# A gated block with mixed-expert tiles: gathers, weight staging and the last folds issued in another order

## The chip, the cores and the metric

One core of one Trainium2 chip runs the kernel. The metric is the device time of one launch in microseconds (us). The names used for the engines are those of the profile: PE is the matrix engine (PEld its weight loads), DVE the vector engine, ACT the scalar engine, POOL is GpSimd, SP the engine that issues most plain transfers.

## The reference

`x` is 4 x 512 x 512, the context 4 x 512 x 128, everything in fp32. Two gated residual steps are computed. The first adds a sparse, symmetrised similarity matrix; the second adds a feed-forward layer with one shared expert and the best 2 of 8 routed experts for each of the 2048 tokens.

```
def _L0_xattn_ref(h, adj_raw, Wq, Wk, gamma_raw):      # one matrix per batch
    sim = jnp.einsum('bhnd,bhmd->bnm', Q, K) / (jnp.sqrt(jnp.float32(d)) * H)
    threshold = jax.lax.top_k(sim, k)[0][:, :, -1:]
    A_learned = jax.nn.sigmoid(sim) * (sim >= threshold)
    A_learned = (A_learned + jnp.swapaxes(A_learned, -1, -2)) * 0.5
    return (1.0 - gamma) * adj_raw + gamma * A_learned

def _L0_ffn_ref(hidden_states, router_w, gate_up_w, down_w, shared_gate_w, shared_up_w, shared_down_w):
    shared = jax.nn.silu(x @ shared_gate_w) * (x @ shared_up_w) @ shared_down_w
    top_val, top_idx = jax.lax.top_k(x @ router_w, K)             # K = 2 of E = 8
    probs = jnp.zeros_like(logits).at[jnp.arange(T)[:, None], top_idx].set(jax.nn.sigmoid(top_val))
    xin = probs.T[:, :, None] * x[None]
    gate, up = jnp.split(jnp.einsum('etd,edf->etf', xin, gate_up_w), 2, axis=-1)
    return shared + jnp.einsum('eti,eid->etd', jax.nn.silu(gate) * up, down_w).sum(axis=0)

x = x + jnp.tanh(g_xattn[0]) * _L0_xattn_ref(ctx_512, _layernorm(x, axis=-1), ...)
x = x + jnp.tanh(g_ffn[0]) * _L0_ffn_ref(_layernorm(x, axis=-1), ...)
```

## The kernel before

Every engine has a program of its own, written out step by step; the order in which the steps stand is the order in which the engine runs them, and semaphores are the only link between engines. Nothing is scheduled by a tool.

The feed-forward layer is cut into 50 **jobs**, numbered 0 to 49. A job is a tile of 128 rows. Sixteen are shared tiles (the shared expert, jobs 0 to 7, 12 to 15 and 19 to 22), and 34 are routed tiles t = 0 to 33, whose rows are gathered from a table in memory that `x2_rows` names. From job 23 on, job j is routed tile t = j - 16. Nine routed tiles (t = 9, 12, 15, 18, 21, 24, 27, 30 and 32; jobs 25, 28, 31, 34, 37, 40, 43, 46 and 48) are **mixed**: each holds four groups of 32 rows that belong to four experts.

A routed job runs like this:

- POOL: `gather(t)` (L529) brings its rows into one of four buffers `xg`; later `scatter(t)` (L550) adds the result to the output. Each scatter waits until the scatter before it has landed (L546), since two tiles may hold the same token. A shared tile's result is added by `shared(j)` (L512).
- DVE: `weight_of(t)` (L2020) waits for the gather and picks the routing weight; `gate(j)` multiplies the two halves (L2030 for routed jobs, L2035 for shared ones).
- PE: `turn_rows(t)` (L1263), `up(j)` (L1292; L1288 for a mixed job, L1281 for a shared one), `turn_h(j)` (L1302), `down(j)` (L1327, or L1318 for a mixed job), and for a mixed job `fold(j)` (L1244), which sums rows of the same token into the bank `f_b[0]`. `down(j)` waits until ACT has read the same bank for job j - 2 (L1312).
- ACT: `turned_rows(t)` (L763), `silu_of(j)` (L745), `turned_h(j)` (L754), `y_of(j)` (L772), which writes the result to one of two buffers `y_sb`, and `folded_y(j)` (L787), which writes a fold's result there. `y_of(j)` must wait until the transfer that reads the buffer for job j - 2 has landed: a scatter (L769) or a shared addition (L771). `y_of(20)` thus waits for `scatter(6)`, which is job 18.

The matrices of a mixed job's four experts are copied out of the big weight tiles first: the up matrices by DVE (`stage_up(m, g)`, L2013, 128x2048, four to a mixed job m), the down matrices by ACT (`stage_down(m, g)`, L783). `up` of a mixed job waits for all four of its copies (L1284), a count over all of them.

The routing plan is finished by `read_plan(1)` on DVE (L1971 to L1978), and `gather(9)` is the first gather that waits for it (L522). `find_twins(k)` (L1989, L1990) prepares the folds from what `twin_rows(k)` on PE leaves.

Of the kernel before, what the change touches and what calls it, by code (L numbers as in the profile page):

```python
# [25 lines left out]
def flamingo_gated_block(nc, x, ctx_in, g_xattn, g_ffn, wq, wk, gamma_raw, router_w, gate_up_w, down_w,  # L26
# [3 lines left out]
    E, _, F2 = gate_up_w.shape  # L30
# [80 lines left out]
    with ExitStack() as stack:  # L111
# [357 lines left out]
        def _(pool):  # L469
# [124 lines left out]
            scatter(5)  # L594
            scatter(6)
            shared(19)
            gather(9)
            gather(10)
# [55 lines left out]
        def _(act):  # L654
# [307 lines left out]
            turned_rows(10)  # L962
            y_of(23)
            y_of(24)
            turned_h(25)
            stage_down(0, 1)
# [120 lines left out]
            turned_h(46)  # L1087
            silu_of(47)
# [3 lines left out]
            folded_y(46)  # L1092
            stage_down(8, 0)
            stage_down(8, 1)
            silu_of(48)
            turned_rows(33)
            y_of(47)
            turned_h(48)
            stage_down(8, 2)
            stage_down(8, 3)  # L1100
# [7 lines left out]
        def _(pe):  # L1108
# [533 lines left out]
            turn_h(47)  # L1642
            fold(46)
            up(48)
# [10 lines left out]
        def _(dve):  # L1655
# [560 lines left out]
            place_units()  # L2216
            read_plan(1)
            gate(22)
            stage_up(0, 0)
            stage_up(0, 1)  # L2220
            gate(23)
            stage_up(0, 2)
            stage_up(0, 3)
            gate(24)
            find_twins(0)
            weight_of(9)
            find_twins(1)
            weight_of(10)
            find_twins(2)
            scatter_rows()  # L2230
            gate(25)
            stage_up(1, 0)
            stage_up(1, 1)
            stage_up(1, 2)
            stage_up(1, 3)
            weight_of(11)
            gate(26)
            weight_of(12)
            gate(27)
            weight_of(13)  # L2240
            gate(28)
            stage_up(2, 0)
            stage_up(2, 1)
            stage_up(2, 2)
            stage_up(2, 3)
            weight_of(14)
            gate(29)
            weight_of(15)
            gate(30)
            weight_of(16)  # L2250
            gate(31)
            stage_up(3, 0)
            stage_up(3, 1)
            stage_up(3, 2)
            stage_up(3, 3)
            weight_of(17)
            gate(32)
            weight_of(18)
            gate(33)
            weight_of(19)  # L2260
            gate(34)
            stage_up(4, 0)
            stage_up(4, 1)
            stage_up(4, 2)
            stage_up(4, 3)
            weight_of(20)
            gate(35)
            weight_of(21)
            gate(36)
            weight_of(22)  # L2270
            gate(37)
            stage_up(5, 0)
            stage_up(5, 1)
            stage_up(5, 2)
            stage_up(5, 3)
            weight_of(23)
            gate(38)
            weight_of(24)
            gate(39)
            weight_of(25)  # L2280
            gate(40)
            stage_up(6, 0)
            stage_up(6, 1)
            stage_up(6, 2)
            stage_up(6, 3)
            weight_of(26)
            gate(41)
# [49 lines left out]
```

## Time and profile before

| what | value |
|---|---|
| median of 3 runs | 403.44 us (403.23 to 403.76) |
| the profiled execution's own time | 403.44 us |
| its span in the profile | 401.7 us |
| PE busy | 366.2 us, 91% of the span |
| DVE, ACT, POOL busy | 228.9, 217.0, 133.8 us |

The span leaves out 1.74 us of the profiled execution, which lie around it. All positions in the text are microseconds from the start of the span. A busy engine in the profile is not one at its limit; what sets the end is read from the waits and from the chain of work that ended last.

### The profile page before, as it was taken

What the parts mean: (1) busy time and instruction counts of PE and PEld (TensorE: products, weight loads), DVE (VectorE), ACT (ScalarE), POOL (GpSimd) and SP (SyncE); (2) the same over time, 40 slices, a digit from 0 to 9 for tenths busy, and PEclk for the clock granted to TensorE, in tenths of its full rate; (3) what the DMA queues carried; (4) which work ended last, traced back from release to release, by engine and by line L of the source; (5) the groups of instructions that cost most, each with busy time, mean ns of one, the idle gap of its engine ahead of it and who ended that gap; (6) DMA issues with size and microseconds to landing.
All of it is one profiled execution on the core that took longest, in us unless ns stands there. A gap on an engine that the chain in (4) does not pass through costs nothing.

```text
span 401.7 us, 6555 instructions
## 1 busy us (share of the span) xinstructions
PE 366.2 (91%) x2013; PEld 202.1 (50%) x2015; DVE 228.9 (57%) x819; ACT 217.0 (54%) x422; POOL 133.8 (33%) x114
## 2 busy tenths in 40 slices
PE   8858689889999999999999999999999999998940
PEld 4314478467755688558955344444344444443310
DVE  1899999998998689842636653342515050505000
ACT  3594877484773696254122476455465637463620
POOL 2201121110534331222303353554636455545231
PEclk9977999999999999999999999999999999999995
DMA  7999960184576542367323444535354454544442
GB/s 225 384 387 381 390 236 8 21 242 129 187 133 184 160 79 29 52 151 168 51 32 79 80 66 94 101 58 105 61 101 77 81 100 70 97 76 85 52 49 29
DMA packets 29353, 51.12 MB, mean 127 GB/s; under 512 B 4614, under 2 KB 7942, under 8 KB 29318
## 3 DMA queue, kind: packets, MB, share of 16 engines
q0 software_dynamic: 9920, 22.16, 32.8%
q1 hardware_dynamic: 19110, 28.40, 20.1%
q8 instruction: 17, 0.28, 0.3%
q14 instruction: 18, 0.15, 0.1%
q10 hardware_dynamic: 288, 0.13, 0.1%
HBM read 28.60 MB, written 22.09 MB: 126 GB/s over the span
## 4 chain that ended last, share of the span: by engine, by line
PE 75%; ACT 8%; DMA 6%; DVE 5%; issue 2%; SPq 1%; POOLq 0%; POOL 0%; DVEq 0%; ACTq 0%
PE gate_up L1292 21%; PE down L1327 16%; PE gate_up L1281 14%; PE gate_up L1288 7%; PE turned_x L1263 4%; PE down L1318 4%; DMA out_dram<-y_sb,tmp 2%; ACT junk L674 2%; PE front L1244 2%; PE turned_h L1302 2%; DMA xs<-in_x_dram 2%; DMA out_dram<-y_sb,idx 2%; PE front L1155 1%; ACT x L711 1%; ACT sim L669 1%
## 5 line engine op out<-in xcount | busy, mean ns | idle before, releaser
L1292 PE MATMUL gate_up<-w_gu,xT 128*128 x200 | 89.9, 593 | 0.8 <-DVE hT L2035 0.7
L550 POOL DMA_INDIRECT out_dram<-y_sb,idx x25 | 49.3, 1971 | 74.4 <-DMA out_dram<-y_sb,tmp 26.9
L1281 PE MATMUL gate_up<-xT,w_shgu 128*128 128x128 f32 x512 | 59.9, 276 | 2.5 <-issue 1.9
L2030 DVE SCALAR_TENSOR_TENSOR h<-gate_up,p_t,silu 128x256 f32<-128x256 f32 x34 | 16.4, 482 | 79.7 <-ACT silu L745 70.7
L1281 PEld LDWEIGHTS gate_up<-xT,w_shgu 128*128 128x128 f32 x512 | 58.6, 192 | 4.4 <-issue 4.1
L772 ACT ACTIVATE y_sb<-down,gates 128x512 f32<-128x512 f32 x50 | 34.3, 687 | 43.0 <-PE down L1327 28.4
L1292 PEld LDWEIGHTS gate_up<-w_gu,xT 128*128 128x128 f32 x200 | 36.3, 190 | 39.2 <-issue 39.1
L529 POOL DMA_INDIRECT xg<-x_rows,idx x34 | 40.3, 1184 | 36.3 <-DMA x_rows<-payl 15.4
L1327 PE MATMUL down<-w_dn,hT 128*128 x100 | 47.2, 596 | 0.0
L745 ACT ACTIVATE silu<-gate_up,p_t 128x256 f32<-128x256 f32 x34 | 16.1, 474 | 49.0 <-PE gate_up L1292 31.6
L2013 DVE COPY sim<-w_gu 128x2048 f32 x36 | 41.9, 1223 | 0.3 <-issue 0.2
L674 ACT ACTIVATE junk<-sim,probe 128x512 int8<-128x512 f32 x44 | 31.2, 713 | 13.4 <-DVE probe L1711 9.8
L783 ACT COPY xs<-w_dn 128x1024 f32 x36 | 36.0, 1045 | 0.6 <-issue 0.3
L1288 PE MATMUL gate_up<-sim,xT 128*32 128x512 f32 x288 | 32.8, 595 | 0.0
L763 ACT COPY xT<-turned_x 128x512 f32<-128x512 f32 x34 | 19.9, 586 | 20.7 <-PE turned_x L1263 19.9
L1327 PE MATMUL down<-w_shdn,hT 128*128 128x512 f32 x64 | 30.3, 599 | 0.0
L512 POOL DMA_DIRECT2D out_dram<-y_sb x16 | 15.1, 989 | 42.2 <-ACT y_sb L772 42.1
L1263 PEld LDWEIGHTS turned_x<-ident,xg 128*128 128x128 f32 x136 | 16.0, 141 | 20.1 <-issue 19.9
L550 POOL DMA_INDIRECT out_dram<-y_sb,tmp x9 | 14.2, 1577 | 34.1 <-DVE p_junk L2020 22.5
L1327 PEld LDWEIGHTS down<-w_dn,hT 128*128 128x128 f32 x100 | 17.2, 190 | 13.3 <-issue 13.3
L2020 DVE SCALAR_TENSOR_TENSOR p_junk<-xg,oh_e 128x8 f32<-128x8 f32 x34 | 5.4, 161 | 31.2 <-DMA xg<-x_rows,idx 31.0
L1263 PE MATMUL turned_x<-ident,xg 128*128 128x128 f32 x136 | 21.0, 277 | 1.2 <-ACT xT L763 0.8
(222 smaller groups left out, 506.3 us busy)
## 6 DMA issues: line engine op xcount, KB each, us to landing
w_gu<-in_L_ffn_gate_up_w_dram SPq DMA_DIRECT2D x8, 1024.0 KB, 11.9
xs<-in_x_dram SPq DMA_DIRECT2D x4, 1024.0 KB, 7.2
w_dn<-in_L_ffn_down_w_dram SPq DMA_DIRECT2D x8, 512.0 KB, 11.1
out_dram<-xs SPq DMA_DIRECT2D x4, 1024.0 KB, 6.3
x_rows<-x SPq DMA_DIRECT2D x4, 1024.0 KB, 4.9
out_dram<-y_sb POOLq DMA_DIRECT2D x16, 256.0 KB, 4.5
w_gu<-in_ctx_dram SPq DMA_DIRECT2D x4, 256.0 KB, 5.5
xg<-x_rows,idx POOLq DMA_INDIRECT x34, 4.1
```

Source lines behind the costliest of these rows:

```text
L529: G.indirect_dma_start(out=xg[:, t % XG, :], out_offset=None, in_=x2_rows[0:2 * N, :] if t < EARLY else x2_rows[:, :], in_offset=bass.Indi ...
L550: G.indirect_dma_start(out=out[0:2 * N, :] if t < EARLY else out[:, :], out_offset=bass.IndirectOffsetOnAxis(ap=rows, axis=0), in_=y_sb[:, ...
L674: ins = A.activation(junk[:, i - SHARE[b]], sim[:, b, i], ACT.Sign, scale=-1.0, bias=probe[:, k, i:i + 1], accum_out=sgn[:, k, i:i + 1])
L763: A.copy(xT[:, x_slot(j)], x_b[:, :].rearrange("p (c t) -> p c t", c=DC)).then_inc(xt_done, 1)
L772: A.activation(y_sb[:, j % 2], y_b[j % 2][:, :], ACT.Copy, scale=gates[:, 1:2]).then_inc(y_done, 1)
L783: A.copy(unit_dn[:, g], w_dn[:, bass.ds(e * (IC * D), IC * D)]).then_inc(dn_staged, 1)
L1263: mm = TE.transpose(x_b[:, c * P:(c + 1) * P], xg[:, t % XG, c * P:(c + 1) * P], ident[:, :])
L1281: mm = TE.matmul(g_b[j % 2][:, f * P:(f + 1) * P], w_shgu[:, c, f * P:(f + 1) * P], xT[:, x_slot(j), c], start=(c == 0), stop=(c == DC - 1))
L1288: mm = TE.matmul(g_b[j % 2][at, :], xT[:, x_slot(j), c, at], unit_gu[:, r, c * F2:(c + 1) * F2], start=(c == 0), stop=(c == DC - 1))
L1292: mm = TE.matmul(g_b[j % 2][:, :], xT[:, x_slot(j), c], w_gu[:, bass.ds(experts[n] * (DC * F2) + c * F2, F2)], start=(c == 0), stop=(c == ...
L1327: mm = TE.matmul(y_b[j % 2][:, :], hT[:, j % 2, c], w, start=(c == 0), stop=(c == IC - 1))
L2013: V.tensor_copy(unit_gu[:, g], w_gu[:, bass.ds(e * (DC * F2), DC * F2)]).then_inc(gu_staged, 1)
```

## The change

Nothing that is computed changes. Steps move to other places of their engine's program, and one copy moves from DVE to ACT.

```diff
@@ POOL @@
             scatter(4)
             scatter(5)
+            gather(9)
+            gather(10)
             scatter(6)
             shared(19)
-            gather(9)
-            gather(10)
             shared(20)
@@ ACT @@
+            def stage_up_here(m, g):
+                act.wait_ge(gu_ps, job_of("M", MIXED[m - 1]) + 1)
+                e = act.value_load(etab_u[0:1, 4 * m + g:4 * m + g + 1], min_val=0, max_val=E - 1)
+                A.copy(unit_gu[:, g], w_gu[:, bass.ds(e * (DC * F2), DC * F2)]).then_inc(gu_staged, 1)
...
             turned_rows(10)
+            stage_down(0, 1)
             y_of(23)
             y_of(24)
             turned_h(25)
-            stage_down(0, 1)
             stage_down(0, 2)
...
             turned_h(46)
+            stage_up_here(8, 3)
             silu_of(47)
             turned_rows(32)
             y_of(46)
             turned_h(47)
-            folded_y(46)
             stage_down(8, 0)
             stage_down(8, 1)
+            stage_down(8, 2)
+            stage_down(8, 3)
             silu_of(48)
             turned_rows(33)
+            folded_y(46)
             y_of(47)
             turned_h(48)
-            stage_down(8, 2)
-            stage_down(8, 3)
@@ PE @@
             turn_h(47)
+            up(48)
             fold(46)
-            up(48)
             turn_rows(33)
@@ DVE @@
+            gate(22)
             read_plan(1)
-            gate(22)
             stage_up(0, 0)
+            gate(23)
             stage_up(0, 1)
-            gate(23)
             stage_up(0, 2)
-            stage_up(0, 3)
             gate(24)
             find_twins(0)
+            stage_up(0, 3)
             weight_of(9)
...
             gate(28)
+            weight_of(14)
             stage_up(2, 0)
             stage_up(2, 1)
+            gate(29)
+            weight_of(15)
             stage_up(2, 2)
             stage_up(2, 3)
-            weight_of(14)
-            gate(29)
-            weight_of(15)
             gate(30)
...
+            weight_of(32)
             stage_up(8, 0)
             stage_up(8, 1)
-            stage_up(8, 2)
-            stage_up(8, 3)
-            weight_of(32)
             gate(47)
             weight_of(33)
+            stage_up(8, 2)
             gate(48)
             gate(49)
```

The piece around `gate(28)` repeats for each mixed tile from unit 2 to unit 7; unit 1 is split in the same way around `gate(26)`.

POOL, where shared tile jobs end and the gathers of the second plan begin. L550 is a scatter, L529 a gather, L512 a shared addition. Before:

```order
L550 DMA out_dram<-y_sb,idx 1024x512 x3
L512 DMA out_dram<-y_sb 128x512
L529 DMA xg<-x2_rows,idx 128x520 x2
L512 DMA out_dram<-y_sb 128x512 x3
L529 DMA xg<-x2_rows,idx 128x520
```

Now:

```order
L550 DMA out_dram<-y_sb,idx 1024x512 x2
L529 DMA xg<-x2_rows,idx 128x520 x2
L550 DMA out_dram<-y_sb,idx 1024x512
L512 DMA out_dram<-y_sb 128x512 x4
L529 DMA xg<-x2_rows,idx 128x520
```

The third scatter of the row, `scatter(6)`, and the addition of job 19 now stand behind the two gathers.

DVE, from the end of the routing plan to the first twins. L1971 to L1978 are `read_plan(1)` (six instructions), L2035 is `gate(22)`, L2013 a staging copy, L2030 `gate(23)` and `gate(24)`, L1989 the first of `find_twins(0)`. Before:

```order
L1978 TENSOR_TENSOR oh_e<-front1,iota 128x200
L2035 TENSOR_TENSOR hT<-gate_up0,silu 128x256
L2009 TENSOR_LOAD tmp
L2013 ISA
L2013 COPY sim<-w_gu 128x2048
L2013 ISA
L2013 COPY sim<-w_gu 128x2048
L2030 SCALAR_TENSOR_TENSOR h<-gate_up1,p_t,silu 128x256
```

Now (the same lines have numbers that are 6 higher):

```order
L2041 TENSOR_TENSOR hT<-gate_up0,silu 128x256
L1977 TENSOR_SCALAR unused<-front1,cols 128x25
L1978 SCALAR_TENSOR_TENSOR idx<-front1,unused 128x25
L1979 CAST etab<-front1 1x16
L1981 SCALAR_TENSOR_TENSOR tmp<-front1,unused 128x9
L1983 CAST tmp<-front1 1x36
L1984 TENSOR_TENSOR oh_e<-front1,iota 128x200
L2015 TENSOR_LOAD tmp
L2019 ISA
L2019 COPY sim<-w_gu 128x2048
L2036 SCALAR_TENSOR_TENSOR h<-gate_up1,p_t,silu 128x256
```

The plan is read behind `gate(22)`, one copy stands ahead of `gate(23)` instead of two, and the fourth copy has moved behind the eight instructions of `find_twins(0)`.

PE and DVE at the end, around `up(48)`, the last mixed job. PE before, from `down(46)`:

```order
L1318 MATMUL down0<-xs,hT 32x512 x8
L1302 MATMUL turned_h<-ident,h 128x128 x2
L1244 MATMUL front0<-y_sb,x2 128x512
L1288 MATMUL gate_up0<-sim,xT 32x512 x16
L1254 TENSOR_LOAD etab
```

PE now:

```order
L1324 MATMUL down0<-xs,hT 32x512 x8
L1308 MATMUL turned_h<-ident,h 128x128 x2
L1294 MATMUL gate_up0<-sim,xT 32x512 x16
L1250 MATMUL front0<-y_sb,x2 128x512
L1260 TENSOR_LOAD etab
```

DVE now, from `weight_of(32)` on (L2026; before, four copies stood ahead of it and none behind):

```order
L2026 SCALAR_TENSOR_TENSOR p_junk,p_t<-xg,oh_e 128x8
L2015 TENSOR_LOAD tmp
L2019 ISA
L2019 COPY sim<-w_gu 128x2048
L2019 ISA
L2019 COPY sim<-w_gu 128x2048
L2036 SCALAR_TENSOR_TENSOR h<-gate_up1,p_t,silu 128x256
L2026 SCALAR_TENSOR_TENSOR p_junk,p_t<-xg,oh_e 128x8
L2019 ISA
L2019 COPY sim<-w_gu 128x2048
L2036 SCALAR_TENSOR_TENSOR h<-gate_up0,p_t,silu 128x256
```

`up(48)` has moved ahead of `fold(46)`, and the last copy that DVE makes for it stands behind `weight_of(33)`, which waits for `gather(33)`.

## Rows read from the trace of the kernel before

**Rows 1.** Chain that ended last, time, length, what: the scatter of tile 28.

```profile
363.20 6.65 DMA out_dram<-y_sb,idx
```

**Rows 2.** Windows: stretch, then busy time of PE, PEld, DVE, ACT, POOL; clock, DMA.

```profile
249.86:268.72 18.86, 18.86 (x93) 8.04 (x92) 6.53 (x14) 10.36 (x17) 9.53 (x7) 1.00 0.46 85
```

**Rows 3.** Timeline of PE: start, length, work, in brackets idle time before and releaser.

```profile
222.90 3.64 PE L1288 MATMUL gate_up<-sim,xT 128*32 128x512 f32 x32
230.95 0.44 PE L1302 MATMUL turned_h<-ident,h 128*128 128x128 f32 x2 [0.16 <-DVE h L2030]
...
370.67 1.12 PE L1244 MATMUL front<-y_sb,x 128*128 128x512 f32 x2 [1.16 <-ACT y_sb L772]
371.73 3.64 PE L1288 MATMUL gate_up<-sim,xT 128*32 128x512 f32 x32
```

**Rows 4.** Timeline of POOL: scatter 6, gathers 9 and 10.

```profile
197.13 1.54 POOL L550 DMA_INDIRECT out_dram<-y_sb,idx  x1 [4.22 <-DMA out_dram<-y_sb,idx]
...
211.88 1.06 POOL L529 DMA_INDIRECT xg<-x_rows,idx  x1 [5.21 <-DVE oh_e L1978]
213.25 1.38 POOL L529 DMA_INDIRECT xg<-x_rows,idx  x1 [0.30 <-issue]
```

**Rows 5.** Timeline of DVE: plan, gate 22, two copies, gate 24, weight 9.

```profile
210.62 0.25 DVE L1971 TENSOR_SCALAR unused<-front,cols 128x25 f32<-128x25 f32 x1 [3.45 <-PE front L1226]
...
212.62 0.42 DVE L2035 TENSOR_TENSOR hT<-gate_up,silu 128x256 f32<-128x256 f32 x1 [1.01 <-PE down L1327]
213.24 2.41 DVE L2013 COPY sim<-w_gu 128x2048 f32 x2 [0.20 <-issue]
...
220.58 0.48 DVE L2030 SCALAR_TENSOR_TENSOR h<-gate_up,p_t,silu 128x256 f32<-128x256 f32 x1 [2.27 <-ACT silu L745]
...
223.10 0.16 DVE L2020 SCALAR_TENSOR_TENSOR p_junk<-xg,oh_e 128x8 f32<-128x8 f32 x1
```

**Rows 6.** Timeline of ACT: y of job 20, h of job 23.

```profile
213.50 0.68 ACT L772 ACTIVATE y_sb<-down,gates 128x512 f32<-128x512 f32 x1
219.80 0.37 ACT L754 COPY hT<-turned_h 128x256 f32<-128x256 f32 x1 [5.62 <-PE down L1327]
```

**Rows 7.** Line L550, all scatters: from the start of the issue to landing.

```profile
DMA to landing us min/median/max: 4.6/4.9/7.0
```

**Rows 8.** Line L529, all gathers: the same.

```profile
DMA to landing us min/median/max: 3.3/4.1/4.9
```

**Rows 9.** Timeline of DVE in the steady stretch: weight 15, gate 30.

```profile
257.01 0.17 DVE L2020 SCALAR_TENSOR_TENSOR p_junk<-xg,oh_e 128x8 f32<-128x8 f32 x1 [2.28 <-DMA xg<-x_rows,idx]
...
260.35 0.48 DVE L2030 SCALAR_TENSOR_TENSOR h<-gate_up,p_t,silu 128x256 f32<-128x256 f32 x1 [3.16 <-ACT silu L745]
```

**Rows 10.** Timeline of POOL at the end: scatter 28, gather 33, scatters 29, 30.

```profile
363.20 3.49 POOL L550 DMA_INDIRECT out_dram<-y_sb,idx  x1 [2.57 <-DMA out_dram<-y_sb,tmp]
366.99 1.02 POOL L529 DMA_INDIRECT xg<-x_rows,idx  x1 [0.30 <-issue]
370.62 1.58 POOL L550 DMA_INDIRECT out_dram<-y_sb,idx  x1 [2.60 <-ACT y_sb L772]
376.16 1.55 POOL L550 DMA_INDIRECT out_dram<-y_sb,tmp  x1 [3.97 <-DMA out_dram<-y_sb,idx]
```

**Rows 11.** Timeline of DVE at the end: copies of unit 8, weight 33.

```profile
361.96 4.64 DVE L2013 COPY sim<-w_gu 128x2048 f32 x4
...
371.83 0.17 DVE L2020 SCALAR_TENSOR_TENSOR p_junk<-xg,oh_e 128x8 f32<-128x8 f32 x1 [3.95 <-DMA xg<-x_rows,idx]
```

**Rows 12.** Timeline of ACT at the end: silu 47, folded y 46, rows 33.

```profile
366.89 0.47 ACT L745 ACTIVATE silu<-gate_up,p_t 128x256 f32<-128x256 f32 x1 [2.70 <-PE gate_up L1292]
371.83 0.59 ACT L787 COPY y_sb<-front 128x512 f32<-128x512 f32 x1 [0.95 <-PE front L1244]
...
375.99 0.59 ACT L763 COPY xT<-turned_x 128x512 f32<-128x512 f32 x1
```

More of the change, by code:

```diff
@@ L2228, in _ @@
             weight_of(10)
-            find_twins(2)
-            scatter_rows()
             gate(25)
             stage_up(1, 0)
+            find_twins(2)
             stage_up(1, 1)
+            weight_of(11)
+            scatter_rows()
+            gate(26)
+            weight_of(12)
             stage_up(1, 2)
             stage_up(1, 3)
-            weight_of(11)
-            gate(26)
-            weight_of(12)
             gate(27)
@@ L2251, in _ @@
             gate(31)
+            weight_of(17)
             stage_up(3, 0)
             stage_up(3, 1)
+            gate(32)
+            weight_of(18)
             stage_up(3, 2)
             stage_up(3, 3)
-            weight_of(17)
-            gate(32)
-            weight_of(18)
             gate(33)
@@ L2261, in _ @@
             gate(34)
+            weight_of(20)
             stage_up(4, 0)
             stage_up(4, 1)
+            gate(35)
+            weight_of(21)
             stage_up(4, 2)
             stage_up(4, 3)
-            weight_of(20)
-            gate(35)
-            weight_of(21)
             gate(36)
@@ L2271, in _ @@
             gate(37)
+            weight_of(23)
             stage_up(5, 0)
             stage_up(5, 1)
+            gate(38)
+            weight_of(24)
             stage_up(5, 2)
             stage_up(5, 3)
-            weight_of(23)
-            gate(38)
-            weight_of(24)
             gate(39)
@@ L2281, in _ @@
             gate(40)
+            weight_of(26)
             stage_up(6, 0)
             stage_up(6, 1)
+            gate(41)
+            weight_of(27)
             stage_up(6, 2)
             stage_up(6, 3)
-            weight_of(26)
-            gate(41)
-            weight_of(27)
             gate(42)
@@ L2291, in _ @@
             gate(43)
+            weight_of(29)
             stage_up(7, 0)
             stage_up(7, 1)
+            gate(44)
+            weight_of(30)
             stage_up(7, 2)
             stage_up(7, 3)
-            weight_of(29)
-            gate(44)
-            weight_of(30)
             gate(45)
```

## The prediction

> **What bounds the kernel now.** I read the chain of work that ended last first, from its end backwards. Its last 45 us hang on scatters: tile 28's takes 6.65 us from 363.20 to its landing at 369.85 [rows 1]. Then I read the windows for the long stretch of routed jobs. In a stretch of three jobs, 18.86 us, PE is busy 18.86 us at full clock [rows 2]; six such stretches from 231.00 to 344.16 read alike. So between about 231 and 369.5 PE is the bound, and a change there can only lose. Idle time of PE that something could win lies at the two ends: 0.16 us before 230.95, 1.16 us before the fold at 370.67 [rows 3]. From 370.62 on the end is set by scatters, each waiting for the landing of the one before: scatter 29 starts 0.77 us after 369.85, scatter 30 at 376.16, and three more follow [rows 10]. What to see there is that POOL is idle before them, though the results are ready.
>
> Two places decide, since the change delays something in each: the start of the routed stretch (211 to 231) and the tail (from 363).
>
> **The change part by part.**
>
> *Gathers 9 and 10 ahead of scatter 6.* Before, scatter 6 was issued at 197.13 and gather 9 at 211.88, 1.26 us after `read_plan(1)` began at 210.62 [rows 4, 5]. POOL runs in order, so scatter 6, the addition of job 19 and those of 20 to 22 now queue behind gather 9's wait for the plan. The plan itself comes later: on DVE it stands behind `gate(22)`, which runs at 212.62 and ends at 213.04 [rows 5]. The plan's first instruction then starts at 213.04, gather 9 at 213.04 + 1.26 = 214.30. Issuing a gather took 1.06 us alone and 1.38 beside a copy of DVE [rows 4, 5]; a copy now lies beside each, so 214.30 + 1.38 + 0.30 + 1.38 + 0.30 = 217.66 for scatter 6. It lands 4.9 us later in the median, 4.6 at least [rows 7]; I take 5.2, as its issue begins beside a copy: 222.9.
>
> Who waits: `y_of(20)` needs that landing. It ran at 213.50 [rows 6]. Behind it in ACT's queue are `turned_h(23)`, which ran at 219.80 [rows 6], and `silu_of(24)`. Now `y_of(20)` runs at 222.9 and `turned_h(23)` 0.6 later, at 223.5. The cover was 219.80 - 213.50 = 6.3 us, and the delay of 9.4 us is longer than that.
>
> *The fourth copy behind the twins.* From `turned_h(23)` at 219.80 to the end of `find_twins(0)` at 223.10, where the next instruction starts [rows 5, 6], there are 3.3 us, through `silu_of(24)` and `gate(24)` at 220.58. The same steps now end at 223.5 + 3.3 = 226.8. Only then does the fourth copy run, 1.2 us (2.41 for two, [rows 5]): 228.0, and with 0.1 for the hand-over `up(25)` can start at 228.1. It started at 222.90 [rows 3]. The cost is 5.2 us. Had the POOL order been left alone, the copy would have ended at 223.10 + 1.2, about 224.4 for `up(25)`, a cost of 1.5. The additions of 19 to 22 come late too, but `y_of(22)` would wait to about 228 only, and `down(24)`, which needs it, stands on PE behind `up(25)` (3.64 us, [rows 3]) and `down(23)`. Against this the 0.16 us before `turn_h(25)` go: `gate(25)` no longer has `find_twins(2)` and `scatter_rows` ahead of it. **Start: +5.0 us.** `gate(23)` comes after one copy instead of two and `gate(22)` is untouched; neither had PE waiting.
>
> *The split of the copies in units 1 to 7.* DVE waits for gather 14, copies two, then for gather 15 (257.01), copies two until about 259.5, and `gate(30)` has its silu only at 260.35 [rows 9]. So the second pair fits with 0.9 us to spare, and `up(31)` comes behind that gate on PE only after `up(30)`, `fold(28)`, `down(29)` and `turn_h(30)`. PE is full there before and after: zero, and nothing to win. `stage_down(0, 1)` one place earlier: zero, ACT stands idle for the down product there.
>
> *The tail.* All times here are those of before; the start's 5.0 us come on top. One copy goes to ACT between `turned_h(46)` and `silu_of(47)`. ACT stood idle 2.70 us before 366.89 [rows 12], and a copy of half as many columns takes it about 1 us, so 2 us fit: zero. DVE now makes two copies after `weight_of(32)`, then `gate(47)`, then `weight_of(33)`, which needs gather 33, then the last copy. Gather 33 was issued at 366.99, behind scatter 28's issue of 3.49 us, and landed at 371.83 [rows 10, 11]. With two copies beside scatter 28 instead of four (4.64 us, [rows 11]) its issue should take some 2.3 us, between 1.58 and 3.49 [rows 10]; gather 33 is issued at 363.2 + 2.3 + 0.3 = 365.8 and lands 4.1 (median, [rows 8]) to 4.8 us later, say at 370.1. The copy then takes 1.2 us and its hand-over 0.2: `up(48)` at 371.5. It started at 371.73, behind the fold [rows 3]. So moving it ahead wins nothing like a fold's time, as its last matrix isn't there.
>
> `fold(46)` now stands behind `up(48)`. `turned_rows(33)` came 375.99 - 371.73 = 4.3 us after `up(48)`'s start [rows 3, 12]; the fold lies between, 0.9 us of PE, and `folded_y(46)` follows with 0.5 + 0.6. Scatter 30 starts 0.8 us behind that: 371.5 + 4.3 + 0.9 + 1.1 + 0.8 = 378.6. It started at 376.16, 5.54 after scatter 29 [rows 10], while `folded_y(46)` had been ready at 372.4 [rows 12]. From scatter 30 on each waits for the last, so all of it reaches the end. Scatter 28 landing earlier helps only scatter 29. **Tail: +2.4 us.** If the last copy were there in time, `up(48)` could start at 369.5, and scatter 30 at 376.6: +0.4. If gather 33 lands no earlier than before, `up(48)` starts at 373.3: +4.2.
>
> **Sum.** 401.7 + 5.0 + 2.4 = 409.1 of span, and 1.74 around it: 410.8. The profiled execution has the median's time, 403.44.
>
> **What the page says of copies and issues.** Scatter 28's issue ended at 366.69, just after the four copies at 366.60 [rows 10, 11]; gather 10's ended at 214.63 in the middle of two copies that ran to 215.65 [rows 4, 5]. The Trainium skill, page SBUF — State Buffer, section Who interferes with whom, states that a DVE copy in a two-port mode holds the port it shares with GpSimd for the whole instruction and that the other side blocks until then. Taken strictly, that rule gives the late start below; the row of gather 10 speaks against the strongest form of it.
>
> **The rivals.**
>
> *Late start* (12%). Issues are held off until the copies beside them end, as scatter 28's row suggests. Then gather 9 is issued after the first copy (215.5 + 1.1), gather 10 after the two behind `gate(23)` (218.3 + 1.1), scatter 6 at 219.7, landing 224.6: 1.7 us more, 412.5. Against it: gather 10's 1.38 us.
>
> *Cheap tail* (14%). Gather 33 lands soon enough, or fold and copies overlap better: 410.8 - 2.0 = 408.8. It needs scatter 28 and gather 33 issued without delay, at 1.58 and 1.02.
>
> *Cheap start* (7%). Scatter 6's landing holds up nothing, because ACT reaches `turned_h(23)` in time; only the fourth copy's 1.5 us stay: 403.44 + 1.5 + 2.4 = 407.3. It needs a landing by 219.1, 3.8 us sooner than I reckon.
>
> *Late pairs* (6%). In each of the eight units from 1 on the second pair of copies pushes a gate behind its silu. It decides once a gather lands 0.9 us later than in [rows 9]; at 0.5 us a unit, 4 us: 414.8. For: a gather may take 4.9 us [rows 8]. Against: past the gate there are another 2 us before PE needs it.
>
> *Faster* (5%), the other side. The copies no longer lie over scatter 28's issue, it lands 1.3 us sooner, `y_of(46)` and so PE's 1.16 us wait [rows 3] go, `up(48)` runs in that hole, and scatter 30 starts when scatter 29 has landed. The end comes 1.3 us sooner, 402.1. It decides only if scatter 6 lands by 219.1, the fourth copy ends by 222.9 and gather 33 by 368.3, all three.
>
> The forecast itself has the other 56%.
>
> **How the numbers follow.** The start's bounds: gathers issued at 1.06 and a landing after 4.6 give 5.2 - 1.3, so 3.9; issues of 1.7 and a landing after 5.8 give 6.5. The tail's are 0.4 and 4.2. Together 407.7 to 414.1; both ends at once are unlikely, and the cheap start adds 407.3. I take 407.0 to 413.6 for 8 in 10. A difference under 0.2%, 0.8 us, is about what a measurement of this kernel cannot tell from none. Faster has 4%, the same 1% (the faster case falling short), slower 95%.
>
> **What would show it.** In the trace of after: scatter 6 issued near 217.7, ACT's `y_of(20)` waiting for a DMA until near 222.9, PE idle twice before `up(25)` (in front of `down(22)` and of `up(25)`) and `up(25)` near 228.1; PE again without a gap, 18.86 us for three jobs; then PE idle some 2 us before `up(48)`, released by DVE's copy, and scatter 30 released by `folded_y(46)` with scatter 29 landed 3 us before. It is wrong if scatter 6 lands before 219, if the stretches are longer than 18.86 us, or if scatter 30 follows scatter 29's landing directly.

## The result, and the profile after

| what | before | after |
|---|---|---|
| median, range | 403.37 us (403.23 to 403.76) | 413.48 us (411.94 to 414.79) |
| ratio, 95% interval | | 1.0248 [1.0206, 1.0289] |
| profiled execution, its span | 403.44, 401.7 us | 415.18, 413.4 us |
| PE busy | 366.2 us | 371.2 us |

The changed kernel is 10.1 us slower; 410.8 was forecast, with 407.0 to 413.6 as the range, so 413.48 lies inside it by 0.12 us. All ratios leave out runs in a slower state, of which there were two: 415.03 us of k4_copy_order below, and one of the kernel before measured beside it. The profiled execution lies 1.7 us above its median, and its span is 11.7 us longer than before. Where they went is read from four marks in both traces: the start of `up(24)`, the start of `up(25)`, the issue of scatter 30, and the end. As everything moves, only distances between marks are compared; the forecast's column is worked out from the prediction's own positions with `up(24)` of before at 213.18 (its row is shown below); its `up(25)` is at 228.1 and its `up(48)` at 371.5 + 5.0 = 376.5.

| distance | before | forecast | after | after less before |
|---|---|---|---|---|
| start to `up(24)` | 213.18 | 213.18 | 215.35 | +2.17 |
| `up(24)` to `up(25)` | 9.72 | 14.92 | 15.83 | +6.11 |
| `up(25)` to `up(48)` | 148.83 | 148.4 | 148.65 | -0.18 |
| `up(48)` to scatter 30 | 4.43 | 7.1 | 8.70 | +4.27 |
| scatter 30 to the end | 25.54 | 25.5 | 24.87 | -0.67 |

The first line is time ahead of the changed steps. It is treated with the experiments, since kernels with the same order there differ by as much. In the chain of work that ended last the shares by engine have moved from 75% PE and 6% DMA to these:

```profile
PE 65%; DMA 10%; issue 8%; DVE 7%; ACT 6%; POOL 1%; SPq 1%; POOLq 1%; DVEq 0%; ACTq 0%
```

**The start, in the order of the prediction's steps.** First DVE's timeline after (start, length, work, in brackets idle time and releaser), against [rows 5]: `gate(22)`, then one copy behind the plan, two more, `gate(24)`, and the fourth copy.

```profile
214.79 0.42 DVE L2041 TENSOR_TENSOR hT<-gate_up,silu 128x256 f32<-128x256 f32 x1 [5.42 <-PE down L1333]
...
216.65 1.23 DVE L2019 COPY sim<-w_gu 128x2048 f32 x1 [0.55 <-DVE oh_e L1984]
...
218.19 2.35 DVE L2019 COPY sim<-w_gu 128x2048 f32 x2
227.30 0.48 DVE L2036 SCALAR_TENSOR_TENSOR h<-gate_up,p_t,silu 128x256 f32<-128x256 f32 x1 [6.76 <-ACT silu L745]
...
229.82 1.22 DVE L2019 COPY sim<-w_gu 128x2048 f32 x1
```

POOL's timeline after, against [rows 4]: gathers 9 and 10, scatter 6.

```profile
216.37 1.62 POOL L529 DMA_INDIRECT xg<-x_rows,idx  x1 [21.27 <-DVE oh_e L1984]
218.30 2.36 POOL L529 DMA_INDIRECT xg<-x_rows,idx  x1 [0.30 <-issue]
220.96 1.62 POOL L550 DMA_INDIRECT out_dram<-y_sb,idx  x1 [0.30 <-issue]
```

ACT's timeline after, against [rows 6]: `y_of(20)` and `turned_h(23)`.

```profile
225.94 0.69 ACT L772 ACTIVATE y_sb<-down,gates 128x512 f32<-128x512 f32 x1 [10.17 <-DMA out_dram<-y_sb,idx]
226.53 0.36 ACT L754 COPY hT<-turned_h 128x256 f32<-128x256 f32 x1
```

PE's timeline, first of the kernel before, `up(24)`; then of after, `up(24)`, `down(21)`, `down(22)`, `up(25)`, against [rows 3].

```profile
213.18 3.69 PE L1292 MATMUL gate_up<-w_gu,xT 128*128 x8 [0.70 <-DVE hT L2035]
```

```profile
215.35 3.70 PE L1298 MATMUL gate_up<-w_gu,xT 128*128 x8 [0.68 <-DVE hT L2041]
...
220.00 1.88 PE L1333 MATMUL down<-w_shdn,hT 128*128 128x512 f32 x4
...
226.77 3.50 PE L1333 MATMUL down<-w_shdn,hT 128*128 128x512 f32 x4 [3.57 <-ACT y_sb L772]
...
231.18 3.64 PE L1294 MATMUL gate_up<-sim,xT 128*32 128x512 f32 x32 [0.54 <-DVE sim L2019]
```

One chain runs through all four engines. The plan behind `gate(22)` holds the gathers, their issues take 1.62 and 2.36 us, scatter 6 stands behind them, its transfer lands 4.9 us after 220.96, `y_of(20)` waited 10.17 us for it, and from there `turned_h(23)`, `silu_of(24)`, `gate(24)`, the twins and the last copy take `up(25)` to 231.18. PE is idle ahead of `down(22)` and of `up(25)`, the two places foretold.

**The middle and the clock.** Windows of the kernel after, columns as in [rows 2]: three jobs of the steady stretch, then two stretches at the lower clock.

```profile
240.00:258.86 18.86, 18.86 (x94) 8.04 (x93) 4.67 (x12) 12.25 (x20) 8.83 (x7) 1.00 0.46 85
227.00:230.40 3.40, 3.40 (x6) 1.18 (x5) 3.10 (x14) 2.42 (x4) 1.70 (x2) 0.51 0.61 83
...
380.64:384.05 3.41, 3.41 (x20) 1.08 (x16) 0.00 (x0) 1.31 (x2) 0.00 (x0) 0.50 0.45 71
```

The middle is as it was: 18.86 us of PE in 18.86 us. New in these two places is the granted clock of 0.50, which is the lower level, 1.2 GHz, behind each of PE's two long pauses. `down(22)` took 3.50 us instead of the 1.88 that four products of the same shape, `down(21)`, take at 220.00. `up(48)` has it too.

**The tail.** PE's timeline after, against [rows 3]: `up(48)` and the fold behind it.

```profile
379.83 5.34 PE L1294 MATMUL gate_up<-sim,xT 128*32 128x512 f32 x32 [2.43 <-DVE sim L2019]
385.10 1.13 PE L1250 MATMUL front<-y_sb,x 128*128 128x512 f32 x2
```

POOL's timeline after, against [rows 10]: scatter 28, gather 33, scatters 29 and 30; then DVE's, the two copies beside scatter 28, `weight_of(33)` and the last copy, against [rows 11]; and ACT's, the copy that it took over and `silu_of(47)`.

```profile
371.16 2.41 POOL L550 DMA_INDIRECT out_dram<-y_sb,idx  x1 [2.64 <-DMA out_dram<-y_sb,tmp]
373.87 1.63 POOL L529 DMA_INDIRECT xg<-x_rows,idx  x1 [0.31 <-issue]
377.57 2.19 POOL L550 DMA_INDIRECT out_dram<-y_sb,idx  x1 [2.07 <-DMA out_dram<-y_sb,idx]
388.53 1.56 POOL L550 DMA_INDIRECT out_dram<-y_sb,tmp  x1 [8.76 <-ACT y_sb L787]
```

```profile
372.25 2.36 DVE L2019 COPY sim<-w_gu 128x2048 f32 x2 [0.32 <-issue]
...
378.15 0.17 DVE L2026 SCALAR_TENSOR_TENSOR p_junk<-xg,oh_e 128x8 f32<-128x8 f32 x1 [2.38 <-DMA xg<-x_rows,idx]
...
378.27 1.42 DVE L2019 COPY sim<-w_gu 128x2048 f32 x1
```

```profile
371.97 1.91 ACT L792 COPY sim<-w_gu 128x2048 f32 x1
374.78 0.47 ACT L745 ACTIVATE silu<-gate_up,p_t 128x256 f32<-128x256 f32 x1 [0.90 <-PE gate_up L1298]
```

Scatter 30 was let go by the scatter before it in [rows 10] and is now let go by ACT's `folded_y(46)`, 8.76 us after POOL fell idle. `up(48)` waited 2.43 us for the copy that stands behind gather 33, and then took 5.34 us instead of 3.64.

### The profile page after: what moved, and what is told of

Same layout as the page of the kernel before. It is cut to its first block, busy times and chain, and to the rows that moved or that the text cites. A ratio compares the mean times of both kernels' runs of the same rounds, so it can differ in the third digit from the quotient of the medians.

```text
span 413.4 us, 6558 instructions
## 1 busy us (share of the span) xinstructions
PE 371.2 (90%) x2013; PEld 205.1 (50%) x2015; DVE 229.5 (56%) x818; ACT 218.9 (53%) x423; POOL 140.9 (34%) x114
## 4 chain that ended last, share of the span: by engine, by line
PE 65%; DMA 10%; issue 8%; DVE 7%; ACT 6%; POOL 1%; SPq 1%; POOLq 1%; DVEq 0%; ACTq 0%
PE gate_up L1298 17%; PE down L1333 13%; PE gate_up L1287 12%; PE gate_up L1294 7%; DMA out_dram<-y_sb,tmp 3%; PE turned_x L1269 3%; PE down L1324 3%; DMA out_dram<-y_sb,idx 2%; DMA xs<-in_x_dram 2%; PE front L1250 2%; PE turned_h L1308 2%; PE front L1171 1%; PE front L1161 1%; ACT junk L674 1%; DMA xg<-x_rows,idx 1%
## 5 line engine op out<-in xcount | busy, mean ns | idle before, releaser
L550 POOL DMA_INDIRECT out_dram<-y_sb,idx x25 | 50.3, 2012 | 68.5 <-DMA out_dram<-y_sb,tmp 26.6
L529 POOL DMA_INDIRECT xg<-x_rows,idx x34 | 46.5, 1367 | 52.4 <-DVE oh_e L1984 21.3
L1287 PE MATMUL gate_up<-xT,w_shgu 128*128 128x128 f32 x512 | 61.5, 281 | 2.2 <-issue 1.9
L1287 PEld LDWEIGHTS gate_up<-xT,w_shgu 128*128 128x128 f32 x512 | 60.2, 196 | 4.2 <-issue 3.9
L1294 PE MATMUL gate_up<-sim,xT 128*32 128x512 f32 x288 | 34.5, 621 | 3.0 <-DVE sim L2019 3.0
L1333 PE MATMUL down<-w_shdn,hT 128*128 128x512 f32 x64 | 31.9, 627 | 3.6 <-ACT y_sb L772 3.6
L512 POOL DMA_DIRECT2D out_dram<-y_sb x16 | 16.1, 1050 | 35.9 <-ACT y_sb L772 35.9
L2026 DVE SCALAR_TENSOR_TENSOR p_junk<-xg,oh_e 128x8 f32<-128x8 f32 x34 | 5.6, 165 | 37.9 <-DMA xg<-x_rows,idx 37.7
L550 POOL DMA_INDIRECT out_dram<-y_sb,tmp x9 | 14.2, 1578 | 34.8 <-DVE p_junk L2026 15.6
```

The costliest lines, as they stand in the source:

```text
L529: G.indirect_dma_start(out=xg[:, t % XG, :], out_offset=None, in_=x2_rows[0:2 * N, :] if t < EARLY else x2_rows[:, :], in_offset=bass.Indi ...
L550: G.indirect_dma_start(out=out[0:2 * N, :] if t < EARLY else out[:, :], out_offset=bass.IndirectOffsetOnAxis(ap=rows, axis=0), in_=y_sb[:, ...
L1287: mm = TE.matmul(g_b[j % 2][:, f * P:(f + 1) * P], w_shgu[:, c, f * P:(f + 1) * P], xT[:, x_slot(j), c], start=(c == 0), stop=(c == DC - 1))
L1294: mm = TE.matmul(g_b[j % 2][at, :], xT[:, x_slot(j), c, at], unit_gu[:, r, c * F2:(c + 1) * F2], start=(c == 0), stop=(c == DC - 1))
L1333: mm = TE.matmul(y_b[j % 2][:, :], hT[:, j % 2, c], w, start=(c == 0), stop=(c == IC - 1))
```

## The experiments

The theory after the result: the start costs about 6 us because two delays add up on one chain (gathers in front of scatter 6; plan and fourth copy late on DVE), the tail costs 2.5 us by the copy behind `weight_of(33)`, and 1.7 us more by the low clock on `up(48)`. Rivals: POOL's order alone does the start; the fold behind `up(48)` does the tail; the split copies of the middle cost something; the stretches at the lower clock have nothing to do with the pauses.

All results in one table. S30 is the issue of scatter 30. Ratios are to the kernel before, measured beside each.

| kernel | `up(24)` at | `up(24)` to `up(25)` | `up(25)` to S30 | `up(48)` took | ratio [95%] |
|---|---|---|---|---|---|
| before | 213.18 | 9.72 | 153.26 | 3.64 | 1 |
| after | 215.35 | 15.83 | 157.35 | 5.34 | 1.0248 [1.0206, 1.0289] |
| k1_gathers_first | 212.31 | 10.80 | 153.54 | 3.64 | 1.0032 [1.0015, 1.005] |
| k2_gathers_back | 214.55 | 11.29 | 155.73 | 3.64 | 1.0096 [1.0061, 1.0132] |
| k3_tail_back | 214.24 | 15.81 | 153.79 | 3.64 | 1.015 [1.0118, 1.0182] |
| k4_copy_order | 214.59 | 11.28 | 153.41 | 3.64 | 1.0055 [1.0033, 1.0077] |
| k5_plan_first | 215.47 | 12.88 | 157.17 | 5.27 | 1.0195 [1.0173, 1.0218] |
| k6_copy_ahead | 213.66 | 15.93 | 153.14 | 3.64 | 1.0149 [1.0124, 1.0175] |
| k7_filled | 213.38 | 15.77 | 155.75 | 3.64 | 1.0197 [1.0174, 1.022] |
| k8_tail_mixed | 214.60 | 9.73 | 152.37 | 3.64 | 0.997 [0.9954, 0.9987] |
| k9_fold_sooner | 213.21 | 9.72 | 152.51 | 3.64 | 0.9943 [0.9921, 0.9966] |
| k10_changed_again | 215.27 | 15.91 | 157.38 | 5.21 | 1.0215 [1.0174, 1.0256] |
| k11_middle_only | 214.41 | 9.72 | 153.09 | 3.64 | 1.0001 [0.9983, 1.0019] |

**The start: POOL's order alone.** The kernel before with the two gathers ahead of scatter 6.

```diff
@@ POOL, against before @@
+            gather(9)
+            gather(10)
             scatter(6)
             shared(19)
-            gather(9)
-            gather(10)
```

> The kernel before, with only the order on POOL changed: gathers 9 and 10 ahead of scatter 6 and the addition of job 19. My theory: the plan is still ready at 211.6, so gather 9 goes at 211.9, scatter 6 at 214.9 and lands near 220.3; y_of(20), turned_h(23) and y_of(21) shift by about 1.2 to 2 us, and up(25) waits for turned_rows(9), some 0.9 us later than 222.90: 404.3 us. The rival, that moving the gathers ahead costs the whole of the start by itself and the DVE order nothing, wants about 409. A second rival, that the order on POOL is free, wants 403.4.

ACT's timeline of k1_gathers_first, `y_of(20)`; and PE's, `down(22)` and `up(25)`:

```profile
219.72 0.69 ACT L772 ACTIVATE y_sb<-down,gates 128x512 f32<-128x512 f32 x1 [6.99 <-DMA out_dram<-y_sb,idx]
```

```profile
220.55 1.95 PE L1327 MATMUL down<-w_shdn,hT 128*128 128x512 f32 x4 [0.39 <-ACT y_sb L772]
...
223.11 3.64 PE L1288 MATMUL gate_up<-sim,xT 128*32 128x512 f32 x32 [0.39 <-issue]
```

It costs 10.80 - 9.72 = 1.08 us, and 0.32% in the timing, 1.3 us. Scatter 6 landed at 219.63, and `turned_h(23)` came 8.0 us after `up(24)`, before 6.6. The 1.4 us of that reach `up(25)` as 1.08: it starts when ACT has turned the rows of tile 9, at 223.01. POOL's order alone is not the start's price.

**The start: DVE's order alone, and the change with POOL's order undone.**

```diff
@@ DVE, against before: k4_copy_order @@
+            gate(22)
             read_plan(1)
-            gate(22)
             stage_up(0, 0)
+            gate(23)
             stage_up(0, 1)
-            gate(23)
             stage_up(0, 2)
-            stage_up(0, 3)
             gate(24)
             find_twins(0)
+            stage_up(0, 3)
```

> The kernel before, with only DVE's first stretch changed: gate(22) ahead of the plan, one copy ahead of gate(23), the fourth copy behind find_twins(0). My theory: up(25) waits for that copy and starts near 224.4 instead of 222.90, the rest as before: 404.9 us. The later plan alone holds nothing up, since scatter 6 is long out. The rival, that the later plan delays the gathers and through them PE, wants 406 or more; the rival that the copy is hidden wants 403.4.

```diff
@@ POOL, against after: k2_gathers_back @@
-            gather(9)
-            gather(10)
             scatter(6)
             shared(19)
+            gather(9)
+            gather(10)
```

> The changed kernel with POOL's order put back. My theory: scatter 6 lands near 200 again and the start costs only the copy behind the twins, 1.5 us, so up(25) starts near 224.4; the tail costs what it did, about 3.5 us with its slow clock: 408.3 us. If the order on POOL were not the cause of the start's loss, the time would stay near 413.

PE's timeline of k4_copy_order, `up(25)`:

```profile
225.87 3.64 PE L1288 MATMUL gate_up<-sim,xT 128*32 128x512 f32 x32 [1.49 <-DVE sim L2013]
```

Both give the same start, +1.56 and +1.57, where the prediction put 1.5 for the fourth copy alone. The one wait left is the copy's. The plan is as late here as in the changed kernel and costs nothing by itself, since scatter 6 is out long before. So 1.08 + 1.56 = 2.64 us for the parts, but 6.11 together: the later plan and POOL's order use up one cover, the 6.3 us between `y_of(20)` and `turned_h(23)` of before.

**Which step joins them.** The changed kernel with the plan ahead of `gate(22)`, as before.

```diff
@@ DVE, against after @@
-            gate(22)
             read_plan(1)
+            gate(22)
```

> The changed kernel with read_plan(1) ahead of gate(22) again, everything else as changed. My theory after the first four runs: the two orders cost 1.1 and 1.6 us alone and 6.1 together because the later plan moves both gather issues under DVE's copies (1.62 and 2.36 us instead of 1.06 and 1.38) and scatter 6 behind them. With the plan first, scatter 6 lands near 220 (7 us after up(24) starts) and up(25) waits for the copy behind the twins, 12.4 us after up(24) starts (9.72 in the kernel before, 15.83 in the changed one): 3.4 us less than the changed kernel. The rival, that the two costs simply come from POOL's and the copy's place and the plan's place is free, wants the changed kernel's time.

POOL's timeline of k5_plan_first, gathers 9 and 10, scatter 6; and PE's, `up(25)`:

```profile
214.16 1.05 POOL L529 DMA_INDIRECT xg<-x_rows,idx  x1 [18.97 <-DVE oh_e L1984]
215.51 1.38 POOL L529 DMA_INDIRECT xg<-x_rows,idx  x1 [0.30 <-issue]
217.19 2.60 POOL L550 DMA_INDIRECT out_dram<-y_sb,idx  x1 [0.30 <-issue]
```

```profile
228.35 3.64 PE L1294 MATMUL gate_up<-sim,xT 128*32 128x512 f32 x32 [2.24 <-DVE sim L2019]
```

This one swap takes the start from +6.11 to 12.88 - 9.72 = +3.16 us. Counted from `up(24)`, gather 9 is issued 1.31 us before it instead of 1.02 after it (2.3 us), and the two issues take 1.05 and 1.38 instead of 1.62 and 2.36 (1.6 us); scatter 6 gives some of this back with a longer issue of its own. It lands at 7.55 after `up(24)` instead of 10.51. With the gathers in front of scatter 6 the plan's place is worth 2.95 us. The medians show less of it, 1.0195 against 1.0248 and, for the changed kernel run again (below), 1.0215: that one's runs spread over 411.0 to 415.3 us, k5's over 0.14, and why isn't shown.

**The tail undone.** The changed kernel with the last steps of PE, ACT and DVE as before.

```diff
@@ PE, against after @@
-            up(48)
             fold(46)
+            up(48)
@@ DVE @@
-            weight_of(32)
             stage_up(8, 0)
             stage_up(8, 1)
+            stage_up(8, 2)
+            stage_up(8, 3)
+            weight_of(32)
             gate(47)
             weight_of(33)
-            stage_up(8, 2)
```

> The changed kernel with the tail (up(48), fold(46), the copies of unit 8) put back on PE, ACT and DVE. My theory: the start keeps its 6 us, the split of the middle copies costs nothing, scatter 30 again follows scatter 29's landing: 409.5 us. The rival, that the whole loss lies at the start and the tail is hidden behind the scatters, wants 412 to 413.

PE's timeline of k3_tail_back, `down(22)` and `up(25)`:

```profile
225.64 3.75 PE L1332 MATMUL down<-w_shdn,hT 128*128 128x512 f32 x4 [3.55 <-ACT y_sb L772]
...
230.05 4.50 PE L1293 MATMUL gate_up<-sim,xT 128*32 128x512 f32 x32 [0.23 <-DVE sim L2018]
```

The tail's loss is gone (153.79, and 0.5 of it is a new thing: here the low clock reached `up(25)`, 4.50 us instead of 3.64). The start's stays: 6.09 by the trace, 6.6 with that 0.5, and 1.5% in the timing is 6.1 us. k2, in turn, keeps the tail without the low clock: 155.73 - 153.26 = 2.47 us, and with the start's 1.57 makes 4.0; measured 0.96%, 3.9 us.

**The copy or the fold.** The changed kernel with the last copy ahead of `weight_of(33)`; the fold stays behind `up(48)`.

```diff
@@ DVE, against after @@
             gate(47)
-            weight_of(33)
             stage_up(8, 2)
+            weight_of(33)
             gate(48)
```

> The changed kernel with the last staging copy ahead of weight_of(33) on DVE. My theory: up(48) no longer waits for gather 33's landing and starts without PE's pause, scatter 30 follows 0.4 us later than in the kernel before instead of 2.5, and the slow clock behind the pause (1.7 us in the changed kernel's trace) cannot come: 2 to 4 us less than the changed kernel. The rival, that up(48) standing ahead of the fold is what costs, wants 1 us less at most.

PE's timeline of k6_copy_ahead, `up(48)`; POOL's, scatters 29 and 30:

```profile
375.72 3.64 PE L1294 MATMUL gate_up<-sim,xT 128*32 128x512 f32 x32
```

```profile
376.12 1.58 POOL L550 DMA_INDIRECT out_dram<-y_sb,idx  x1 [2.09 <-DMA out_dram<-y_sb,idx]
382.73 1.56 POOL L550 DMA_INDIRECT out_dram<-y_sb,tmp  x1 [5.03 <-ACT y_sb L787]
```

`up(48)` starts without a pause, and `up(25)` to scatter 30 is 153.14, 0.1 less than before. The copy's place behind gather 33 is what costs 2.5 us. The order of fold and `up(48)` isn't free, though: scatter 30 waits for `folded_y(46)` and starts 6.61 us after scatter 29, before 5.54 [rows 10]. The 0.1 is what is left of that and of a gain, as scatter 29 starts 146.53 us after `up(25)` instead of 147.72, behind a shorter issue of scatter 28. k8_tail_mixed below has the same copies with the fold ahead and the last steps of ACT as before, and its way to scatter 30 is 152.37, 0.8 us shorter than here.

**Is the clock a cause?** The changed kernel once more, and the changed kernel with products that nobody reads put into the two pauses of PE, 15 ahead of `down(22)` and 10 ahead of `up(48)`.

```diff
@@ PE, against after: k7_filled @@
+            pe.wait_ge(h_ready, 24)
+            keep(g_b[1], 15)
             down(22)
...
             turn_h(47)
+            pe.wait_ge(twins_done, 3)
+            keep(f_b[1], 10)
             up(48)
```

> The changed kernel with matrix products that nobody reads (15 ahead of down(22), 10 ahead of up(48), each 128x512 in bf16) in PE's two pauses. They leave every wait where it is. My theory: the pauses before down(22) and up(48) are what PE's clock falls behind; filled, up(48) takes 3.64 us again instead of 5.34, and the time is 0 to 1.7 us less, 1 us in the mean, as one of two traces with that pause had the slow stretch. The start stays at 15.8 us from up(24) to up(25), since DVE's copy sets it and not PE's clock. The rival, that the slow stretches have nothing to do with the pauses, wants no change.

k10_changed_again is the changed kernel itself.

> The changed kernel once more, for its time beside the others of this call and for a second trace. My theory: 15.8 us from up(24) to up(25) and a pause of 2.4 us before up(48) again; 7.0 us from up(48) to scatter 30 if no slow clock falls on it, 8.7 if one does; the start of up(24) lies anywhere between 212.3 and 215.5, as in the nine traces so far, since nothing ahead of it is changed. 411 to 413.5 us.

PE's timelines, of k7_filled, of k10_changed_again and of k2_gathers_back:

```profile
221.08 3.43 PE L1127 MATMUL gate_up<-ones 128*128 128x512 bf16 x15
224.74 1.96 PE L1337 MATMUL down<-w_shdn,hT 128*128 128x512 f32 x4 [0.23 <-ACT y_sb L772]
...
229.15 3.64 PE L1298 MATMUL gate_up<-sim,xT 128*32 128x512 f32 x32 [2.24 <-DVE sim L2027]
...
375.19 2.34 PE L1127 MATMUL front<-ones 128*128 128x512 bf16 x10
377.89 3.64 PE L1298 MATMUL gate_up<-sim,xT 128*32 128x512 f32 x32 [0.36 <-DVE sim L2027]
```

```profile
379.99 5.21 PE L1294 MATMUL gate_up<-sim,xT 128*32 128x512 f32 x32 [2.60 <-DVE sim L2019]
```

```profile
374.56 3.64 PE L1294 MATMUL gate_up<-sim,xT 128*32 128x512 f32 x32 [2.52 <-DVE sim L2019]
```

Two answers. At the tail the clock has a price: with the pause filled `up(48)` takes 3.64 us and `up(25)` to scatter 30 is 155.75, 1.6 us less than in after. The 2.49 us that it stays above before are the wait alone. At the start it has none: `down(22)` is 1.5 us shorter, `up(25)` waits 2.24 us instead of 0.54 for the same copy, and the distance is 15.77 instead of 15.83. But the low clock isn't certain: of the changed tail's four unfilled traces three have it after pauses of 2.43, 2.31 and 2.60 us, and k2 does not after 2.52. The timing says as much more weakly, 1.0197 against 1.0215 and 1.0248 with intervals that touch.

**The middle alone.** The kernel before with units 1 to 7 split as in the change.

```diff
@@ DVE, against before, units 2 to 7 alike @@
             gate(28)
+            weight_of(14)
             stage_up(2, 0)
             stage_up(2, 1)
+            gate(29)
+            weight_of(15)
             stage_up(2, 2)
             stage_up(2, 3)
-            weight_of(14)
-            gate(29)
-            weight_of(15)
```

> The kernel before with only the copies of units 1 to 7 split and their weights placed as changed. My theory: PE is full there, the second pair of copies fits before the next gate: the time of before within 0.3 us. The rival, that pairs of copies push a gate behind its silu, wants 0.5 us and more for each of seven units, 407 us.

Windows of k11_middle_only:

```profile
48.39:51.80 3.41, 3.41 (x18) 3.41 (x18) 3.20 (x16) 3.41 (x8) 1.01 (x1) 0.50 0.75 292
240.00:258.86 18.86, 18.86 (x94) 8.04 (x93) 6.37 (x14) 10.36 (x19) 10.12 (x6) 1.00 0.48 85
```

1.0001: the middle is worth nothing. It also bears on the 2.17 us ahead of `up(24)`: the program there is that of before, and yet `up(24)` starts at 214.41, while k6 and k7, with the changed order, have 213.66 and 213.38. Over the 13 traces it starts between 212.31 and 215.47. The six traces with a low-clock stretch that begins between 47.8 and 49.6 us (after, k2, k4, k5, k10, k11) have 214.41 to 215.47, the other seven 212.31 to 214.60. What decides whether the stretch comes is open, and the two groups overlap; the change is not needed for it. Part of the profiled execution's 11.7 us is therefore no price of the change, which fits the median's 10.1.

**A version that is slightly faster.** The kernel before, with one copy of unit 8 moved to ACT and the third left ahead of `weight_of(33)`; the fold stays ahead of `up(48)`.

```diff
@@ ACT, against before: k8_tail_mixed @@
             turned_h(46)
+            stage_up_here(8, 3)
             silu_of(47)
@@ DVE @@
+            weight_of(32)
             stage_up(8, 0)
             stage_up(8, 1)
-            stage_up(8, 2)
-            stage_up(8, 3)
-            weight_of(32)
             gate(47)
+            stage_up(8, 2)
             weight_of(33)
```

> The kernel before with only unit 8's copies changed: one on ACT ahead of silu_of(47), two on DVE behind weight_of(32), one behind gate(47) and ahead of weight_of(33); fold(46) stays ahead of up(48). My theory: scatter 28's issue takes 2.4 us instead of 3.5, it lands 1 us sooner, y_of(46) and the fold don't wait, and scatters 29 to 33 and the end come about 0.9 us sooner: 0.2% less than the kernel before. The rival, that the issue under the copies hides behind the landing anyway, wants the time of before.

k9_fold_sooner adds one swap on ACT.

```diff
@@ ACT, against k8_tail_mixed: k9_fold_sooner @@
-            turned_rows(30)
             folded_y(43)
+            turned_rows(30)
```

> The run with unit 8's copies spread (k8_tail_mixed) and, on ACT, folded_y(43) ahead of turned_rows(30). My theory: the end hangs on scatters 27 to 33 in a row, and scatter 27 is started by folded_y(43), not by scatter 26's landing (2.1 us earlier in the kernel before). Moved one step ahead, it starts scatter 27 about 0.5 us sooner, and the end comes 0.5 us sooner than in k8_tail_mixed; PE's up(46) still has its rows in time. The rival, that PE sets scatter 28 and after, wants the time of k8_tail_mixed.

POOL's timeline of k8_tail_mixed, scatters 27 and 28; PE's, the fold and `up(48)`; POOL's of k9_fold_sooner, scatter 27:

```profile
359.14 1.60 POOL L550 DMA_INDIRECT out_dram<-y_sb,tmp  x1 [4.14 <-DVE p_junk L2026]
...
364.75 2.36 POOL L550 DMA_INDIRECT out_dram<-y_sb,idx  x1 [2.70 <-DMA out_dram<-y_sb,tmp]
```

```profile
371.38 1.12 PE L1250 MATMUL front<-y_sb,x 128*128 128x512 f32 x2 [0.44 <-ACT y_sb L772]
372.43 3.64 PE L1294 MATMUL gate_up<-sim,xT 128*32 128x512 f32 x32
```

```profile
357.81 1.60 POOL L550 DMA_INDIRECT out_dram<-y_sb,tmp  x1 [3.19 <-issue]
```

k8 shortens scatter 28's issue from 3.49 us [rows 10] to 2.36, the pause ahead of the fold from 1.16 [rows 3] to 0.44, and the way from `up(25)` to scatter 30 by 0.9 us. It is faster than the kernel before by 0.3%, with an interval that ends short of 1. k9 was to bring scatter 27 forward and did not: from `up(24)` it starts after 144.60 us, in k8 after 144.54. `folded_y(43)` did end 0.9 us sooner, but scatter 27 then waited for the landing of scatter 26, which had itself started 1.0 us later than in k8, behind an issue of scatter 25 of 3.42 us instead of 2.65. Its time is the best measured, 402.06 us, 0.9943 [0.9921, 0.9966], but what it has over k8 isn't found in the traces, and the two intervals overlap. Both gains are small; both kernels have lower medians than the two of this case.

## Why the prediction came out as it did

- **The direction and the chain: right.** Scatter 6 behind the gathers, `y_of(20)` behind its landing, the fourth copy behind the twins, the copy of unit 8 behind gather 33 and scatter 30 behind `folded_y(46)` all stand in the trace, with PE idle at the places named.
- **Start, +5.0: 6.1 measured; the term of the gathers' issues was too small.** Gather 9 came 1.02 us after `up(24)`, 1.12 foretold. The two issues were put at 1.38 us each and took 1.62 and 2.36, together 1.2 us more. The landing was 4.9 us after the issue, not 5.2, and from it to `up(25)` went 5.3 instead of 5.2. Sum: +0.9 against the forecast's 14.92, nearly all of it the issues.
- **The late start as a rival** put scatter 6 at 6.5 us behind `up(24)`, the forecast at 4.5; it was 5.6, midway. Both issues did end just after a copy's end: gather 9's at 217.99 with the copy's at 217.88, gather 10's at 220.66 with the second copy's at 220.54. The Trainium skill, page SBUF — State Buffer, section Who interferes with whom, says that a two-port copy of DVE keeps GpSimd off the shared port for the whole instruction; these rows agree with it for a single copy. What I had taken for the exception, gather 10 of before that ended at 214.63 [rows 4], fits too: the first of its two copies must have ended near 213.24 + 1.2 = 214.44. It looks as if an issue can get through between two copies, and so "until the copies end" was too strict and 1.38 too mild. Why gather 10 of before took 1.38 us and that of after 2.36, each beside two copies, is not shown.
- **The fourth copy alone, 1.5: right** (1.56 and 1.57). That the late plan and the gathers in front of scatter 6 use up the same cover of `y_of(20)` was in the working, and the runs bear it out: 1.08 and 1.56 alone, 6.11 together.
- **Middle, zero: right** (1.0001), and `stage_down(0, 1)` with it: k2 has it moved and k4 has not, and their starts are 11.29 and 11.28.
- **One copy on ACT, zero: right.** It took 1.91 us, where the prediction reckoned about 1 for half the columns and so 2, and it fitted, as `silu_of(47)` went on waiting for PE (0.90 us idle).
- **Tail, +2.4: right as a wait, short by the clock.** `up(25)` to `up(48)` was 148.65 (148.4 foretold); from `up(48)` to scatter 30 k2 and k7 have 7.01 (7.1). In after it is 8.70. The sum priced `up(48)` at 3.64 us whatever came ahead of it, though it foretold a pause of some 2 us right there. That missing term is 1.7 us. "If the last copy were there in time" was put at +0.4; k6, which has it there, came out at -0.1.
- **The end:** scatter 30 to the end took 0.7 us less; the eleven others have 24.92 to 25.36 there, so before's 25.54 is the longest of all. No change was foretold there, and no cause is shown.
- **The rest of the miss.** 413.48 - 410.8 = 2.7 us; 0.9 of the start and 1.7 of the clock make 2.6. The fit is closer than the traces allow: in the one of after the span is 4.3 us above the forecast's 409.1, 2.2 of it ahead of `up(24)`.
- **That the time fell inside the range is in part luck.** The start's 6.1 us lie under its upper bound of 6.5, which had longer issues in it. The tail's upper bound, +4.2, was for a gather 33 that lands late. The tail did cost 4.1 us, but 1.7 of it by the clock, which no bound contained. k10, the same kernel again, had a median of 413.65 us, outside the range, with the kernel before at 404.19 beside it. The late start's 412.5 is nearer to 413.48 than 410.8 is, though it has no clock in it either.
- **Cheap tail and cheap start.** The first needed issues of 1.58 and 1.02 us for scatter 28 and gather 33, which took 2.41 and 1.63. The second needed scatter 6 to land 5.9 us after `up(24)`; it came after 10.5, and after 7.3 in k1.

## What to carry to other kernels

When a step is put in front of another on an in-order queue, ask what the new first step waits for: here two gathers that wait for the plan took a scatter with them that before was issued 14.75 us ahead of them, and a plan read one step later cost 3 us where the queue alone cost 1. Delays that share one cover must be priced together, and an order that seems to cost nothing, as that of fold and `up(48)`, may hide a loss and a gain. And where a forecast opens a pause on the matrix engine, price the work behind it at the lower clock as well.

## What the runs showed of the hardware

- The issue of an indirect transfer on POOL is longer beside DVE's copies. A gather took 1.01 to 1.07 us alone, and 1.38, 1.62 to 1.64 or 2.35 to 2.36 beside copies; a scatter about 1.6 alone, 2.19 to 2.60 beside one or two copies and up to 3.49 beside a row of four. Several of these issues ended 0.1 to 0.2 us behind the end of a copy; gather 33 of after ended 0.9 behind the last (375.50 and 374.61).
- PE's granted clock fell to 0.50 behind pauses of only 2.31, 2.43 and 2.60 us (k5, after, k10), and not behind 2.52 (k2) nor behind 2.24 at the start (k5, k7).
- The low clock cost only where PE's own work was what was waited for: 1.5 us on `down(22)` vanished in the wait for DVE, 1.7 us on `up(48)` went to the end in full.
- The time ahead of `up(24)` was 213.18, 214.60, 213.21 and 214.41 us in four traces whose order there is the same (before, k8, k9, k11), and 212.31 to 215.47 over all 13; a comparison of two single traces would take that for an effect.
